# Naming 32 instead of 128 contraction rows in the second score pass of an attention stage

### What does this kernel compute?

```python
q = _rope(split(c @ wq), pos); k = _rope(split(c @ wk), pos); v = split(c @ wv)   # 16 heads, HD = 4
scores = jnp.einsum('bhqd,bhkd->bhqk', q, k) / jnp.sqrt(jnp.float32(HD))
scores = jnp.where(causal, scores, -jnp.inf)
attn = jax.nn.softmax(scores, axis=-1)
o = jnp.einsum('bhqk,bhkd->bhqd', attn, v)
...
gate = ...                                                  # top 2 of 8 experts
y = einsum(silu(t @ w1) * (t @ w3) @ w2, gate)
x = x + gated_recurrence(xn) + attention_and_experts(xn)
```

### What was edited?

In the second score pass, where a step holds one head (512 and 384 queries), both operands of the matmul are sliced to the 32 partitions of that head. Steps of two and four heads keep 128 rows. The 96 rows left out are zero in `kpad`, so the same scores come out; number, order, moving columns, output and semaphores of the matmuls are as before.

```diff
                     for i, j in enumerate(heads):
+                        rows = slice(32 * j, 32 * j + 32) if len(heads) == 1 else slice(0, 128)
                         last = pe.matmul(s2[s % 2][:, w * i:w * (i + 1)],
-                                         part[:, GH * g + j, 128 * (kt % TILES):128 * (kt % TILES + 1)],
-                                         q2T[:, u % 2, CHUNK - w:CHUNK], start=True, stop=True)
+                                         part[rows, GH * g + j, 128 * (kt % TILES):128 * (kt % TILES + 1)],
+                                         q2T[rows, u % 2, CHUNK - w:CHUNK], start=True, stop=True)
                     last.then_inc(s2_full, 1)
```

### What did one profiled run look like?

The page is one execution under the profiler, slowest core; times in us unless marked ns, Lnnn a source line. Parts: engine busy times, 40 slices in busy tenths (PEclk is TensorE's granted clock), DMA queues, the critical chain, the costliest instruction groups (busy, mean ns, idle before and its releaser), DMA issues.

```text
span 532.3 us, 7910 instructions
## 1 busy us (share of the span) xinstructions
PE 447.7 (84%) x2789; PEld 248.8 (47%) x2822; DVE 393.2 (74%) x634; ACT 296.1 (56%) x523; POOL 231.5 (43%) x292
## 2 busy tenths in 40 slices
PE   3465998998889889977998998878879889889885
PEld 2333543334343425543434432346557667667663
DVE  2847779887959575789887793046996988898795
ACT  2112855774576647654676677754646545545643
POOL 6512353356320433441213202056476585586573
PEclk9767999999999999999999999979999999999999
DMA  3062100000001000100012000030004004000000
GB/s 95 0 218 79 41 2 0 1 1 1 1 14 29 1 1 1 41 2 1 1 42 119 0 1 4 0 159 0 0 1 179 2 0 174 5 1 2 20 1 20
DMA packets 9158, 16.78 MB, mean 32 GB/s; under 512 B 1504, under 2 KB 8352, under 8 KB 8352
## 3 DMA queue, kind: packets, MB, share of 16 engines
q1 hardware_dynamic: 8016, 16.06, 8.8%
q10 hardware_dynamic: 1104, 0.22, 0.2%
HBM read 13.06 MB, written 1.11 MB: 27 GB/s over the span
## 4 chain that ended last, share of the span: by engine, by line
PE 48%; DVE 25%; ACT 11%; issue 8%; POOL 6%; DMA 1%; ACTq 0%; DVEq 0%; POOLq 0%
PE pv L1033 11%; PE s L1015 9%; DVE negm L766 8%; ACT P L615 6%; DVE hid_lo L880 5%; PE s L989 4%; PE s L986 3%; ACT qkT L589 2%; DVE hid L872 2%; PE s L1095 2%; PE s L1097 2%; PE misc L957 2%; PE s L1096 2%; PE s L991 2%; PE misc L1042 1%
## 5 line engine op out<-in xcount | busy, mean ns | idle before, releaser
L615 ACT ACTIVATE P<-s 128x512 f32<-128x512 f32 (+1 forms) x304 | 165.8, 574 | 94.7 <-PE s L1015 91.5
L766 DVE TENSOR_REDUCE negm<-s 128x1 f32<-128x640 f32 (+6 forms) x176 | 176.9, 1026 | 50.0 <-PE s L991 48.4
L549 POOL TENSOR_TENSOR gated_sb<-silu_sb,gate_all 128x512 f32<-128x512 f32 x64 | 92.3, 1450 | 54.5 <-ACT silu_sb L640 40.6
L1015 PE MATMUL s<-q2T,kpad_words 128*128 128x512 bf16 (+3 forms) x367 | 102.0, 327 | 7.0 <-ACT P L615 4.4
L523 POOL TENSOR_SCALAR_AFFINE_SELECT P<-P 128x512 f32<-128x512 f32 x64 | 42.4, 664 | 146.6 <-ACT P L615 146.6
L1033 PE MATMUL pv<-P,vaug 128*32 128x512 f32 (+3 forms) x768 | 82.5, 502 | 5.8 <-POOL P L523 5.3
L989 PE MATMUL s<-kpad_words,qkT 128*128 128x128 bf16 (+3 forms) x254 | 69.1, 306 | 6.8 <-DVE negm L766 5.1
L640 ACT ACTIVATE silu_sb<-s 128x512 f32<-128x512 f32 x64 | 38.2, 599 | 64.8 <-PE s L1097 61.4
L1015 PEld LDWEIGHTS s<-q2T,kpad_words 128*128 128x128 bf16 x384 | 32.4, 98 | 73.0 <-ACT P L615 59.3
L880 DVE TENSOR_TENSOR hid_lo<-hid,hid_hi 128x512 fp32r<-128x512 f32 x64 | 62.7, 980 | 2.6 <-ACT hid_hi L655 2.5
L991 PE MATMUL s<-msk,idh 128*128 128x128 bf16 x256 | 53.7, 224 | 1.2 <-DVE negm L766 1.2
(11 more groups left out here) (172 smaller groups left out, 589.4 us busy)
## 6 DMA issues: line engine op xcount, KB each, us to landing
gate_all<-gate_rows SPq DMA_DIRECT2D x4, 2048.0 KB, 7.2
kpad_words<-qkT SPq DMA_DIRECT2D x16, 128.0 KB, 2.6
kpad_words<-in_w SPq DMA_DIRECT2D x1, 2048.0 KB, 7.8
xin<-in_x SPq DMA_DIRECT2D x4, 256.0 KB, 4.2
w_sb<-in_w SPq DMA_DIRECT2D x1, 1024.0 KB, 9.6
out<-rec SPq DMA_DIRECT2D x2, 256.0 KB, 2.3
out<-A SPq DMA_DIRECT2D x2, 256.0 KB, 2.3
W_sb<-in_W SPq DMA_DIRECT2D x1, 128.0 KB, 9.4
```

The lines of the kernel that those rows point to most:

```text
L549: pool.tensor_tensor(gated_sb[:, e % 2], silu_sb[:, e % 2], gate_all[:, n % 2, k // 2, :], ALU.mult)\
L615: act.activation(P[:, quad % 2, heads[0]:heads[-1] + 1, 0:w], s2[s % 2][:, 0:w * len(heads)].rearrange("p (j q) -> p j q", q=w), ACT.Exp, ...
L766: dve.tensor_reduce(negm[:, u % 2, t, heads[0]:heads[-1] + 1], src, axis=AX.X, op=ALU.max, negate=True).then_inc(s1_free, 1)
L1015: last = pe.matmul(s2[s % 2][:, w * i:w * (i + 1)], part[:, GH * g + j, 128 * (kt % TILES):128 * (kt % TILES + 1)], q2T[:, u % 2, CHUNK - ...
```

### How long did it take before?

| what | value |
|---|---|
| time, median of 3 runs (lowest to highest) | 533.78 us (532.2 to 534.85) |
| the profiled execution, span | 532.3 us |
| PE, DVE, ACT, POOL busy over the span | 84%, 74%, 56%, 43% |
| granted TensorE clock, mean | 0.970 |
| PE / DVE / ACT busy, 100 to 150 us | 44.00 / 43.05 / 30.89 us |
| PE / DVE / ACT busy, 150 to 200 us | 43.55 / 34.07 / 32.03 us |
| granted clock from 50 to 350 us, every 50 us stretch | 1.00 |
| second score pass, first and last start | 50.4 and 349.8 us |
| share of the chain that ended last: PE, DVE, ACT | 48%, 25%, 11% |
| of it: pv L1033, second pass L1015, max L766 | 11%, 9%, 8% |

### What was expected?

PE was taken as nearly the bound, busy 44 of every 50 us from 50 to 350 us. Borders of 20 us less overlap of 7 us gave 13 us of PE, a third reaching the end, 4 us: 538 us, range 527 to 551.

### What happened to the run time?

The edit cost 4.5% of the run time.

The changed kernel took 564.51 us (median of 4 runs, 554.59 to 571.53) against 533.81 us before: 1.045 times the time before, 95% interval 1.039 to 1.051. The profiled execution spans 552.9 us, 20.6 more than before.

What follows compares the result with a forecast made beforehand.

Steps and rivals of the forecast that it cites:

- the borders between 128-row and 32-row matmuls: Entry into and exit from runs of narrow steps not bordering pv: about 0.1 us each, some 300 borders in 187 runs.
- a third of the borders is hidden where PE waits: Of some 300 borders, a third cost nothing because PE waits there anyway, leaving 200, or 20 us of PE.
- a third of PE's extra work reaches the end: Of 13 us net extra PE work, about a third lengthens the kernel, given some 12% slack and DVE's chain share: 4 us.
- overlapping neighbouring steps: At 69 places two successive narrow steps may run together: at most 0.2 us each, 14 us of PE; half taken, 7 us.
- the clock plays no part: The prediction's sum has no term for the clock, only borders, overlap and the share reaching the end.

### Why the direction was right and the size wrong

- **That the borders between 128-row and 32-row matmuls cost about 0.1 us each of PE: right, and the main cause of the measured outcome: about 14.5 of the 20.6 us that the profiled execution got longer.** With a 32-row matmul of 64 columns added ahead of each stretch of one-head steps, and all steps left at 128 rows, the kernel took 553.5 us; with the same added matmul at 128 rows it took 536.71 us. The difference, 16.8 us, is the borders: the two kernels differ in the height of the added matmul alone, at clocks of 0.967 to 0.976 and 0.966 to 0.988. In the changed kernel the second pass follows a 128-row matmul of 128 columns after 0.15 us instead of 0.06, and the weights of a fill behind a step are loaded 0.32 us after the step's start, where 0.215 was the distance before. By the Trainium skill (TensorEngine Tiling (Array Packing), Key Properties) a change of the tiling mode drains TensorE; the trace agrees, with 0.1 us at each. The prediction read its price in part from a row in which pv's weight load starts 0.31 us after the step, but that row names the exponential as what the load waited for. The same 0.31 us stands in the trace of before without such a wait, so the price is sound:

```profile
161.23 0.38 PE L1015 MATMUL s<-q2T,kpad_words 128*128 128x512 bf16 x1
161.54 0.16 PEld L1033 LDWEIGHTS pv<-P,vaug 128*32 128x32 f32 x8 [0.23 <-issue]
```

- **That a third of the borders is hidden where PE waits, and that a third of PE's extra work reaches the end: wrong, too low.** Together these two steps let 0.1 times 2/3 times 1/3, 0.022 us, of a border reach the end. There are 187 stretches of one-head steps in PE's order; 37 of them follow pv and 46 are followed by it, where a border was paid already. So the change adds 150 and 141, 291 borders, and the added matmuls 150 and 187, 337. 16.8 us over 337 is 0.050 us a border at the end of the kernel, half of what it costs PE. 291 of them are 14.5 us, where the prediction had 4 us in all. PE had slack in busy time, but ACT is fed by it: idle time ahead of the exponentials rose by 22 us, from 94.7 to 117.1, the clock's part in it included.
- **That overlapping neighbouring steps gives 7 us of PE back: about right for PE, but none of it was seen at the end.** Where two steps start together PE saves 0.21 us (0.32 against 0.53 us to the next fill), and 30 of the 69 neighbouring pairs did, some 6 us. But with all narrow steps put on the same 32 rows, so that none can overlap, the kernel took 555.84 us, no more than the changed kernel's 554.59 to 571.53; at one mean clock, 0.952, their spans are 554.1 and 552.9 us. A likely reason, not tested, is ACT: it takes 574 ns for each exponential, one after the other, whether the two scores come together or 0.21 us apart, and with two banks the next step waits for ACT. By the Trainium skill (TensorE: Matmul & The Clock Gate, Why this matters for your kernels) matmuls on different row tiles run concurrently, with starts at most 4 ns apart; the trace agrees, with starts 3 ns apart and two steps in 0.39 us, the length of one. With only the neighbouring steps on 32 rows, all overlaps kept and 92 borders added, the kernel took 542.7 us and was still 1.7% slower than before, part of it by a clock of 0.951 to 0.963.
- **That the clock plays no part: it was put at nothing without a reason, and that was wrong.** The changed kernel's runs had mean clocks of 0.952, 0.949, 0.920 and 0.914, and took 554.59, 559.75, 569.27 and 571.53 us, in that order; the kernel before had 0.966 to 0.983. Twice the missing clock times the span is the time at half clock: 53 us in the 552.9 us span, 98 us in the 569.8 us span of the slowest run. The 16.9 us between those two runs over 45 us is about 0.38 us lost for each us at half clock. The kernel with 64-row steps gives nearly the same: 550.4 us at 0.958 and 558.3 us at 0.937 are 7.9 us for 24, or 0.33. Before, it was 32 us, 24 of them ahead of the attention, so by this estimate the profiled run lost some 8 us (21 times 0.38) and the slowest some 25 us. Taking 8 from its 20.6 leaves 12.6 for the borders, near the 14.5 from above. The two prices add up to no better than some 3 us: with only the neighbouring steps on 32 rows they make 4.6 and 8 us, and the profiled execution of that kernel was 9.1 us longer than the one before.
- **What lowers the clock.** Not the pauses at the borders: the kernel with more borders (337) but 128-row steps held 0.967 to 0.976, and was at full clock all through the attention in its trace. Not the overlap: without it the last unit ran at 0.54 all the same, where the changed kernel had 0.57. All kernels whose steps name fewer rows were lower than before, 0.914 to 0.963. With the last unit alone back at 128 rows, that unit ran at full clock, and the kernel took 554.78 us (553.8 to 555.25), none of four runs near 570. So the lower clock goes with steps that name fewer rows. That the idle rows are the reason is not shown: 64 rows gave 0.937 to 0.958, no better than 32, its last unit ran at full clock in its trace although those rows were idle, and half-clock stretches fell in other places from kernel to kernel. Nor is it shown why two of the changed kernel's four executions had 0.914 and 0.920. So the split between borders and clock is firm for the borders, and an estimate for the clock.

In short, the change had three parts: borders (about 13 to 15 us), clock (some 8 to 25 us, differing from run to run) and overlap (nothing that could be seen). The prediction let 4 us reach the end in all, where the median rose by 30.7: it had the borders at less than half of their size, took the overlap off them, and left out the clock.

### What carries over to other kernels?

Naming fewer contraction rows shortened no matmul here (0.38 to 0.39 us for 512 columns at either height). All that it can give is overlap of neighbours on different rows, and that would need matmuls of one shape in long stretches and a reader of their output that keeps up; no run here shows a case where it pays. Between 128-row matmuls each change of height cost PE 0.1 us, so group matmuls by shape first, or leave the zero rows in. To price it without touching the rest, add a tiny matmul of the other height and the same one at full height, and compare the two.

### What did the runs show that I had not expected?

- Busy time in the records doesn't tell whether the clock will hold. In the changed kernel it fell to half at 346 us, and PE had been busy for 8.27 us of 335 to 345 us; from 345 to 355 us it held with 64-row steps at 8.24 and with the added 32-row matmuls at 8.07. The 9.20 us of the changed kernel from 345 to 355 us is no sign of more work, as each matmul takes longer there. At half clock eight pv matmuls took 1.94 us instead of 1.06:

```profile
353.27 1.94 PE L1034 MATMUL pv<-P,vaug 128*32 128x512 f32 x8
```

The same eight with 64-row steps:

```profile
352.77 1.06 PE L1034 MATMUL pv<-P,vaug 128*32 128x512 f32 x8
```

- With the rows of some matmuls changed, the times spread: the kernel before stayed within 532.2 to 536.0 us over all its runs, the changed kernel ran from 554.6 to 571.5.
